# A graph attention stage: gate products and the mean ahead of the first pair's attention

## The diff under test

On TensorE `gates(att)` and `mean(att)` move from behind the first pair's attention products to the beginning of the slot. On ScalarE the same two (the gates' tanh, the copy of the mean) move ahead of the front's norm.

```diff
@@ ScalarE, slot @@
                     if tail is not None and pr == 0:
                         turned(tail, PAIRS - 1)
+                    if att is not None and pr == 0:
+                        gates(att)
+                        mean(att)
                     if f is not None:
                         for step, *args in front_before[pr]:
                             step(f, *args)
-                    if att is not None and pr == 0:
-                        gates(att)
-                        mean(att)
                     if att is not None and pr > 0:
                         turned(att, pr - 1)
@@ TensorE, slot @@
             def slot(att, f, tail):
+                if att is not None:
+                    gates(att)
+                    mean(att)
                 for pr in range(PAIRS):
                     if att is not None:
                         if pr == 0:
...
                                           start=m == 0, stop=m == NT - 1).then_inc(prob_used.sem, 1)
-                    if att is not None and pr == 0:
-                        gates(att)
-                        mean(att)
                     if f is not None:
                         for step, *args in front_before[pr]:
                             step(f, *args)
```

## The computation

```python
h = jnp.maximum(_layernorm(x, axis=-1), 0.0)          # feat_in of the graph layer
def _L0_gnn_ref(feat_in, adj, W, b, w_src, w_dst, H_w, H_b):
    h = jnp.einsum('bnd,ade->bane', feat_in, W)
    th = jnp.tanh(h)
    attn_src = jnp.einsum('bane,aeo->bano', th, w_src)
    attn_dst = jnp.einsum('bane,aeo->bano', th, w_dst)
    attn = attn_src + jnp.swapaxes(attn_dst, 2, 3)
    attn = jnp.where(attn >= 0, attn, LEAKY_ALPHA * attn)
    attn = jnp.where(~adj[:, None, :, :], jnp.float32(-999.0), attn)
    attn = jax.nn.softmax(attn, axis=-1)
    feat_out = jnp.einsum('banm,bame->bane', attn, h) + b
    ...
    gate = jax.nn.sigmoid(feat_in @ H_w.T + H_b)
    return gate * feat_out + (1.0 - gate) * feat_in
```

## The kernel as it stood

| | before |
|---|---|
| time, median of 3 runs | 2054.54 us (2053.82 to 2059.7) |
| profiled execution: own time / span | 2060.09 / 2058.0 us |
| mean granted TensorE clock | 0.964 |
| TensorE matmul busy, whole span | 1828.8 us (89%) |
| VectorE busy | 1417.3 us (69%) |
| ScalarE busy | 1039.3 us (51%) |

### One profiled run, no edit

How to read it: one execution, slowest core, us unless ns; L and a number is a source line. 1 busy time by engine, 2 the same in 40 slices (tenths; PEclk the granted TensorE clock), 3 DMA queues, 4 the chain that set the end, 5 groups by cost and what they waited for, 6 DMA issues and landing times.

```text
span 2058.0 us, 30396 instructions
## 1 busy us (share of the span) xinstructions
PE 1828.8 (89%) x9744; PEld 1128.2 (55%) x9744; DVE 1417.3 (69%) x2877; ACT 1039.3 (51%) x2392; POOL 527.3 (26%) x477
## 2 busy tenths in 40 slices
PE   3999999999999999911899999999999999999996
PEld 2555555555555555400556666666666666666664
DVE  3777777777777777833666677676766767666653
ACT  3444444444444444312565566655666566655552
POOL 0000000000000000008643365434653355534100
PEclk9999999999999999965999999999999999999998
DMA  3233333333333333233323223331233313332011
GB/s 103 108 120 122 129 129 129 129 129 129 129 129 129 129 129 109 93 110 103 100 97 133 98 72 104 127 128 67 96 110 133 122 50 116 113 132 72 19 47 57
DMA packets 105617, 220.23 MB, mean 107 GB/s; under 512 B 12706, under 2 KB 74548, under 8 KB 105460
## 3 DMA queue, kind: packets, MB, share of 16 engines
q1 hardware_dynamic: 96148, 205.52, 28.9%
q10 hardware_dynamic: 9312, 12.79, 1.7%
HBM read 154.32 MB, written 63.95 MB: 106 GB/s over the span
## 4 chain that ended last, share of the span: by engine, by line
PE 33%; issue 6%; ACT 5%; DVE 5%; DMA 4%; POOL 2%; ACTq 1%; SPq 0%; DVEq 0%; POOLq 0%
PE a_ps_f L1263 12%; PE a_ps_p L1314 6%; PE a_ps_o L1327 6%; PE a_ps_s L1303 5%; PE a_ps_m L1263 3%; DVE a_raw L1465 2%; ACT a_prob L1196 2%; ACT a_h L1146 2%; DMA a_rdn_all<-rdn_rows_scratch 1%; DMA a_raw<-raw_scratch 1%; DVE a_prob L1422 1%; DMA a_hmean<-hmean_scratch 1%; DMA rdn_rows_scratch<-a_rdnT 1%; ACTq L1172 1%; ACT a_guest L1208 1%
## 5 line engine op out<-in xcount | busy, mean ns | idle before, releaser
L770 DVE SCALAR_TENSOR_TENSOR g_prob<-g_g_all,g_qb,g_adjT 128x512 f32<-128x512 f32 x768 | 515.3, 742 | 87.7 <-PE g_ps_o L639 87.0
L639 PE MATMUL g_ps_o<-g_prob,g_h 128*33 128x512 f32 x1536 | 381.6, 615 | 24.7 <-DVE g_prob L770 24.7
L1196 ACT ACTIVATE a_prob<-a_prob,a_neg_max 128x512 f32<-128x512 f32 x384 | 273.5, 715 | 123.1 <-DVE a_neg_max L1422 123.1
L1422 DVE CUSTOM_DVE_ANT_0 a_prob<-a_ps_s,a_mask 128x512 f32<-128x512 f32 x384 | 249.0, 686 | 81.4 <-PE a_ps_s L1303 81.0
L639 PEld LDWEIGHTS g_ps_o<-g_prob,g_h 128*33 128x33 f32 x1536 | 91.6, 112 | 245.4 <-issue 187.3
L1314 PE MATMUL a_ps_p<-a_ident,a_prob 128*128 128x128 f32 x1536 | 209.7, 279 | 13.7 <-ACT a_prob L1196 13.7
L379 POOL TENSOR_TENSOR g_rstd<-g_mv,g_minus_half 128x4 f32<-128x4 f32 x16 | 23.3, 1455 | 770.4 <-DVE g_mv L690 755.3
L1327 PE MATMUL a_ps_o<-a_probT,a_v 128*64 128x512 f32 x768 | 207.6, 619 | 5.7 <-DVE a_context L1447 4.3
L1314 PEld LDWEIGHTS a_ps_p<-a_ident,a_prob 128*128 128x128 f32 x1536 | 164.2, 140 | 86.7 <-issue 59.0
L1409 DVE SCALAR_TENSOR_TENSOR a_s_lo<-a_ps_f,a_b_cols,a_s_hi 128x512 fp32r<-128x512 f32 x96 | 72.1, 751 | 199.3 <-ACT a_s_hi L1160 163.3
L1202 ACT ACTIVATE a_probT<-a_ps_p 128x512 f32<-128x512 f32 x192 | 114.1, 594 | 140.2 <-PE a_ps_p L1314 136.3
(11 more groups left out here) (147 smaller groups left out, 3777.8 us busy)
## 6 DMA issues: line engine op xcount, KB each, us to landing
g_g_all<-g_rows_scratch SPq DMA_DIRECT2D x96, 512.0 KB, 5.3
raw_scratch<-g_raw SPq DMA_DIRECT2D x16, 794.0 KB, 4.8
a_raw<-raw_scratch SPq DMA_DIRECT2D x16, 794.0 KB, 7.2
g_xin<-x SPq DMA_DIRECT2D x16, 768.0 KB, 5.8
h_scratch<-g_h SPq DMA_DIRECT2D x16, 768.0 KB, 3.3
gate_scratch<-g_gate SPq DMA_DIRECT2D x16, 768.0 KB, 3.3
a_gate<-gate_scratch SPq DMA_DIRECT2D x16, 768.0 KB, 8.8
a_h<-h_scratch SPq DMA_DIRECT2D x16, 768.0 KB, 9.4
```

The lines of the kernel that those rows point to most:

```text
L639: pe.matmul(ps_o[pr % 2][64 * a:64 * a + GE + 1, :], h2[att.parity][:, m, h], prob[:, n % 8], start=m == 0, stop=m == NT - 1).then_inc(pro ...
L770: dve.scalar_tensor_tensor(out=prob[:, n % 8], in0=g_all[:, g_slot(b, pr) + a], scalar=qb[p][:, m, h:h + 1], in1=adjT[p][:, m], op0=ALU.ma ...
L1196: act.activation(tile, tile, ACT.Exp, bias=neg_max[:, h, t:t + 1], scale=-1.0, accum_out=den[:, h, t:t + 1]).then_inc(exp_done.sem, 1)
L1422: dve.tensor_tensor_reduce(out=prob[:, prob_slot(b, g, t, a)], in0=ps_s[a][:, :], in1=mask[b.parity][:, t], scale=-1.0 / AE ** 0.5, scalar ...
```

## On the chip

Run time went down by 2.8%.

| | before | after |
|---|---|---|
| median | 2054.18 us (4 runs, 2053.22 to 2059.7) | 1997.69 us (4 runs, 1996.4 to 1998.84) |
| ratio, 95% interval | | 0.972 (0.9708 to 0.9732) |
| profiled execution: own time / span | 2060.09 / 2058.0 us | 1998.84 / 1995.5 us |
| mean granted TensorE clock | 0.964 | 0.968 |
| VectorE / ScalarE busy | 1417.3 / 1039.3 us | 1418.3 / 1041.9 us |

The kernel is 56.5 us faster, 2.8%. I had forecast 47 us; the measured time lies 1.3 us under my range.

What follows compares the result with a forecast made beforehand. TensorE, busy over nine tenths of a slot of about 53 us, was taken to set the time. Fifteen slots at 3.2 us (3.4 less 0.2) took 48 from 2054.5, giving 2006.5; forecast 2007 us, 8 in 10 between 1999 and 2022.

Steps and rivals of the forecast that it cites:

- fifteen equal slots of 3.2 us: Graph stage: each of fifteen slots with both an attended batch and a front gains 3.2 us, together 48 us.
- the wait and the slow feeding would both go: First pair's attention on TensorE: 1.44 us of wait and 1.96 us of slow feeding vanish, 3.4 us a slot.
- the work covers the whole 5.4 us of writing: Slot's beginning: gate products and mean, 8.5 us, put first, cover the 5.4 us in which VectorE writes the tiles.
- TensorE loses time at one place only: Graph stage: TensorE stands still or is fed too slowly only at the first pair's attention, 3.4 us a slot.
- The size of the wait: Before the first pair's attention: TensorE waits 1.44 us a slot for the first probability tile.
- The norm on ScalarE: ScalarE, before h0's transposes: h0 ready at 11.8 us, needed at 12.1; 0.2 us a slot taken off for failures.
- The first and the last slot: Ends of the graph stage: first slot counted among fifteen at 3.2 us; the last, without a front, gains about nothing.
- The way to the other side: Late norm delays transposes, hT split and pair 2 by say 4.5 us: 2071 us; slower by over 0.3%: chance 0.03.

## Review

### Why the prediction was right in its mechanism and short in its sum

The main cause: TensorE, the engine that sets the pace of the graph phase, began each slot (the attention of one batch beside the front of the next) with the batch's first attention products, whose probability tiles VectorE was only then writing. It waited 1.7 us and was then fed a tile each 0.67 us, so that the 16 products took 5.59 us instead of 3.63. With 8.7 us of gate and mean products ahead, which need none of these tiles, both are gone: the steady slot fell from 52.82 to 49.23 us, and the kernel from 2054.18 to 1997.69 us.

The step that failed is the size of the gain. I added up fifteen equal slots of 3.2 us, 48 us, and nothing for the last one. The traces show 7.1 us in the first slot, 3.59 us in an undisturbed one of the fourteen behind it, 1.2 us in the last, and about 1.2 us in all from the clock; so the gain, 56.5 us by the medians, was larger than my range allowed. The terms one by one:

**That the wait and the slow feeding would both go: right, and tested.** One gate product moved ahead (1.74 us of work in front of the attention) shortened the steady slot by 1.75 us, and the kernel took 2030.88 us; two (3.5 us) shortened it by 3.48 us, with 2003.48 us; all four and the mean by 3.59 us. The gain follows the work moved until 3.6 us are covered, and then stops. A long unbroken run of products was not needed. I had written that the work covers the whole 5.4 us of writing; less is enough: with two products moved, the attention ran in its full 3.63 us from 203.37 us on, while VectorE wrote tiles until 205.89.

**That TensorE loses time at one place only: wrong, though it cost nothing here.** Between 60 and 900 us of the trace before, TensorE waited 19.1 us for the tiles, but also 19.3 us for ScalarE's copies ahead of the turns and 17.7 us for ScalarE's rows of the factors. The change left these two (18.8 and 17.7 us after).

**The size of the wait: 0.25 us a slot too small, a term of the sum that was mis-sized.** I took the 1.44 us of idle time that the timeline showed before the first product. It is counted from the recorded end of the turn (the four transposes ahead of it), 0.66 us after their start, while after the change the next product starts 0.41 us after the turn's start (294.32 and 294.73). From start to start it was 2.10 us before (316.76 and 318.86). So 1.69 us were to be had. The Trainium skill says of this in "Perfetto Trace Analysis" (Tensor Engine Instruction) that the end time of a TensorE instruction is worked out from its size and not observed. The trace agrees: these products begin before the recorded end of the turn.

**The norm on ScalarE: I took off 0.2 us a slot for nothing.** I put its end 0.3 us ahead of TensorE's need; it was 0.36 us ahead (306.65 and 307.01), and the waits of TensorE from 60 to 900 us show none for it. These two errors (0.45 us, less 0.06 us that the moved products take longer than before) are the difference between 3.2 us a slot and the 3.59 us measured, 5.5 us over 14 slots.

**The first and the last slot: priced as steady and as zero.** The first slot with an attended batch gained 7.1 us and not 3.2. No older batch is being finished there, so TensorE had nothing to do before the first tiles: it waited 5.64 us and then ran at half clock (granted 0.50 from 53.40 to 56.40 us), its attention taking 6.15 us. Its first attention in the trace before, and the stretch behind the wait (us, its length, then busy time of PE, PEld, DVE, ACT and POOL, the granted clock, DMA share, GB/s):

```profile
53.42 6.15 PE L639 MATMUL g_ps_o<-g_prob,g_h 128*33 128x512 f32 x16 [5.64 <-DVE g_prob L770]
```

```profile
53.40:56.40 3.00, 2.98 (x7) 1.14 (x9) 3.00 (x5) 0.00 (x0) 0.15 (x1) 0.50 0.15 61
```

The gate products now fill that gap. With only two of them moved this slot took 49.38 us against 46.37 with all. In the last slot, without a front, the attended batch took 1.2 us less (39.88 us before and 38.67 us after, from its first turn to its last), where I had put zero: its first attention had been fed slowly too, and took 4.61 us before and 3.63 us after. Together these are 5 us.

**The clock: left out, about 1.2 us.** Before the change the 13 middle slots took 52.96 us on average, although an undisturbed one took 52.82 us, together 1.8 us more. In seven of them the granted clock fell to 0.50 for a while, in six of these in the first attention (a slot with a mean of 0.97 took 53.1 us). After the change it stood at 1.00 in all 13; eleven took 49.2 us, and the other two are 0.5 us longer together without any fall.

The terms add up to more than 56.5 us: 7.1 + 14 x 3.59 + 1.2 = 58.6 us, and 59.8 us with the clock. This is, but for 0.3 us, the difference of the two traces in this phase, 60.1 us. But the trace before was taken from an execution 5.9 us over its median and the one after from one 1.2 us over. Where the quicker executions of the kernel before saved their time no trace shows, so the 3.3 us between this sum and the 56.5 us of the medians are not settled.

**The way to the other side: it exists, and hangs on the half of the change that looks incidental.** I had it that the norm on ScalarE could come late, by more than what is won. With ScalarE's order changed alone the norm was late and the kernel took 2123.19 us. With TensorE's order changed alone it took 2083.78 us: the fourth gate product needs the bank of the first, whose tanh then stands behind the norm. In a steady slot TensorE waited 3.73 us there, and the next 19 products took 1.5 us longer (4.93 us instead of 3.39), nine of them at a granted clock of 0.50. The gain needs both orders.

### What to carry to other kernels

Where the pacing engine starts a round with work whose input is just being written, put ahead of it work that is ready; what this is worth is the wait plus the slow feeding behind it, and the cover needed is only that sum (3.6 us here), not the producer's whole time. Look at what frees the buffers of the moved work, and move that engine's step with it: each half of this change alone made the kernel slower, TensorE's by 1.3% and ScalarE's by 3.2%. Price the first and the last round on their own.

### What the runs showed of the hardware

A pause of TensorE can cost more than its length. After the 3.73 us wait in the kernel with TensorE's order alone, the granted clock stood at 0.50 (1.2 GHz) for about 3 us. The first product there took 0.69 us and the next ones 0.52 us, where 0.34 us is usual at 1.00 (2.4 GHz). The Trainium skill tells of two clock levels, and of an idle stretch as what brings the lower one, in "TensorE: Matmul & The Clock Gate" (What's actually happening); the rows at 0.50 and 1.00 agree. The fall was not the same each time: the kernel before has the same 1.44 us wait in steady slots that kept 1.00 throughout and in others that showed 0.50 behind it. Why it fell in some and not in others is not shown. These are two such stretches of it (stretch in us, its length, then busy time of PE, PEld, DVE, ACT and POOL, the granted clock, DMA share, GB/s):

```profile
318.80:324.40 5.60, 5.54 (x17) 1.14 (x17) 5.60 (x12) 0.94 (x2) 0.78 (x1) 1.00 0.00 0
```

```profile
160.50:163.50 3.00, 3.00 (x9) 0.94 (x7) 3.00 (x6) 0.00 (x0) 0.00 (x0) 0.50 0.02 5
```
